# Layer 1 attention scores from VectorE dot products and a product with ones; leaky ReLU and softmax sums on ScalarE; a new order of all queues

### Which function is being tuned?

```python
def _gat(inp, adj_mask, W, a):
    h = inp @ W
    f1 = h @ a[:F_, 0]
    f2 = h @ a[F_:, 0]
    e = leaky_relu(f1[:, :, None] + f2[:, None, :], 0.2)
    if adj_mask is not None:
        e = where(adj_mask > 0, e, NEG_INF)
    return elu(softmax(e, axis=2) @ h)

# layer 1, on h = relu(layernorm(x)); x is (128, 128, 256)
out = relu(h @ mlp1_w + mlp1_b);           residual = out
out = elu(_gat(out, None, W_fc, a_fc)) + residual
out = relu(out @ mlp2_w + mlp2_b);         residual = out
out = elu(_gat(out, adj, W_hand, a_hand)) + residual
x = x + relu(out)
# layer 2: e = leaky_relu(ei + ej), mask, softmax, att @ Wh, elu;  x = x + ...
# layer 3: softmax(mask(q @ k.T / sqrt(64))) @ v, then @ wo.T + bo; x = x + ...
# layer 4: e = leaky_relu((h @ W1) @ (h @ W2).T), mask, softmax, @ (h @ W3), relu; x = x + ...
```

### What was edited?

The folded weights of layer 1 (`fa1_w`, `fa2_w`), their two folds, the products `f1` and `f2` (defined like each other, over 4 and 2 chunks of 128) and ScalarE's `rows` go. Instead the vectors `a_fc` and `a_hand` are loaded, repeated on all partitions, in place of the loads of the transposed `W_fc` and `W_hand`. VectorE multiplies each graph's `h` with each vector and accumulates (`dots`), puts one result on a diagonal (`diag`), and TensorE multiplies a matrix of ones with it (`s1`, `s2`); the other result is the bias of the leaky ReLU. All leaky ReLUs become one ScalarE activation (Prelu), and the softmax sums of all four layers are accumulated by the exponentials. Semaphores that two stages shared are split in two, the last three inputs share semaphores with the first three, and the step lists of four engines and `BANK_JOBS` are new throughout: later units' steps stand at other places among each other, and the last steps of units 6 and 7 in layer 4 alternate.

```diff
...
-        fa1_w, fa2_w, fah_w = sb("fa1_w", [P, HC, P], f32r), sb("fa2_w", [P, FC, P], f32r), sb("fah_w", [P, FC, P], f32r)
+        fah_w = sb("fah_w", [P, FC, P], f32r)
+        fc_a, hand_a = sb("fc_a", [P, 2, HID]), sb("hand_a", [P, 2, F])
...
-        f_plan = [("w_fcT", staged(bz[1], bt[0]), "a_fc", right_small[:, 0:HC * 2], fa1_w, HC, HC, 2),
-                  ("w_handT", staged(b3[0]), "a_hand", right_small[:, 16:16 + FC * 2], fa2_w, FC, FC, 2),
-                  ("w_l1T", staged(b3[1]), "a_l1", right_small[:, 32:32 + FC * 2 * HEADS], fah_w, FC, FC, 2 * HEADS),
+        right_small = sb("a_right", [P, FC * 2 * HEADS])
+        f_plan = [("w_l1T", staged(b3[1]), "a_l1", right_small[:, :], fah_w, FC, FC, 2 * HEADS),
...
+                    sp.dma_start(fc_a[:, :, :].rearrange("p k n -> p (k n)"),
+                                 ins["a_fc"].rearrange("(a n) -> a n", a=1).to_broadcast([P, 2 * HID])).then_inc(rows_loaded, 16)
...
-                def f1(u):
-                    psum = claim("f1", u)
-                    pe.wait_ge(S["m1_ready"], at(u, 2, 1))
-                    need_fold(u, "fa1")
-                    project_terms(psum, fa1_w, pair(a_mid, u), HC).then_inc(J["f1"].full, 1)
...
                 def s1(u):
                     psum = claim("s1", u)
-                    pe.wait_ge(*taken("f1", u))
-                    for g in range(G):
-                        r = slice(g * N, (g + 1) * N)
-                        last = nc.tensor.matmul(psum[:, r], ap(u)[:, r], aq(u)[:, r], start=True, stop=True)
-                    last.then_inc(J["s1"].full, 1)
+                    pe.wait_ge(S["a1_diag"], at(u, 1, 0))
+                    nc.tensor.matmul(psum[:, 0:T], ones[:, :], apt[u % A_UNITS][:, :], start=True, stop=True).then_inc(J["s1"].full, 1)
...
                     nc.tensor.matmul(pairs(psum[:, 0:T]), ident_bf[:, :], mask_gt[:, :].unsqueeze(1).to_broadcast([P, G, N]), start=True, stop=False)
-                    for g in range(G):
-                        r = slice(g * N, (g + 1) * N)
-                        last = nc.tensor.matmul(psum[:, r], ap(u)[:, r], aq(u)[:, r], start=False, stop=g == G - 1)
-                    last.then_inc(J["s2"].full, 1)
+                    nc.tensor.matmul(psum[:, 0:T], ones[:, :], apt[u % A_UNITS][:, :], start=False, stop=True).then_inc(J["s2"].full, 1)
...
-                def rows(u, which):
-
-                    name = ("f1", "f2")[which]
-                    act.wait_ge(*full(name, u))
-                    if (u, which) == (0, 0):
-                        act.wait_ge(consts_ready, 1)
-                    f = bank(name, u)[0:4, 0:T]
-                    nc.scalar.activation(ap(u), f, ACT.Identity, bias=row1[0:4, :], scale=row0[0:4, :])
-                    nc.scalar.activation(aq(u), f, ACT.Identity, bias=row0[0:4, :], scale=row1[0:4, :]).then_inc(J[name].taken, 1)
...
-                def scaled(u, which):
+                def lrelu(u, which):
                     name = ("s1", "s2")[which]
                     act.wait_ge(*full(name, u))
-                    nc.scalar.activation(at_(u), bank(name, u)[:, 0:T], ACT.Copy, scale=-SLOPE).then_inc(S["a_t_ready"], 1)
+                    for g in range(G):
+                        r = slice(g * N, (g + 1) * N)
+                        last = nc.scalar.activation(az[u % A_UNITS][:, r], bank(name, u)[:, r], ACT.Prelu, bias=a_src[u % A_UNITS][:, g:g + 1], alpha=SLOPE)
+                    last.then_inc(J[name].taken, 1)
 
                 def exp(u, which):
 
-                    act.wait_ge(S["a_z_max"], at(u, 2, which))
+                    act.wait_ge(S[f"a{which + 1}_z_max"], at(u, 1, 0))
                     for g in range(G):
                         z = az[u % A_UNITS][:, g * N:(g + 1) * N]
-                        last = nc.scalar.activation(z, z, ACT.Exp, bias=a_max[u % A_UNITS][:, g:g + 1], scale=-1.0)
-                    last.then_inc(S["a_exp"], 1)
+                        last = nc.scalar.activation(z, z, ACT.Exp, bias=a_max[u % A_UNITS][:, g:g + 1], accum_out=a_sum[u % A_UNITS][:, g:g + 1])
+                    last.then_inc(S[f"a{which + 1}_exp"], 1)
...
-                def b_scaled(u, g):
+                def b_lrelu(u, g):
                     act.wait_ge(*full("1s", u, g))
-                    nc.scalar.activation(bt[bs(u)][:, g, :], bank("1s", u, g)[:, :], ACT.Copy, scale=-SLOPE).then_inc(S["b_t_ready"], 1)
+                    nc.scalar.activation(bz[bs(u)][:, g, :], bank("1s", u, g)[:, :], ACT.Prelu, alpha=SLOPE).then_inc(J["1s"].taken, 1)
 
                 def b_exp(u, l, g):
 
-                    act.wait_ge(S["b_z_max"], at(u, 2 * G, (l - 1) * G + g))
+                    act.wait_ge(S[f"b{l}_z_max"], at(u, G, g))
                     src = bz[bs(u)][:, g, :] if l == 1 else bank("2s", u, g)[:, :]
                     for h in range(HEADS):
                         last = nc.scalar.activation(bz[bs(u)][:, g, h * N:(h + 1) * N], src[:, h * N:(h + 1) * N], ACT.Exp,
-                                                    bias=b_max[bs(u)][:, g, h:h + 1], scale=-1.0)
-                    last.then_inc(S["b_exp"] if l == 1 else J["2s"].taken, 1)
+                                                    bias=b_max[bs(u)][:, g, h:h + 1], scale=1.0 if l == 1 else -1.0,
+                                                    accum_out=b_sum[bs(u)][:, g, h:h + 1])
+                    last.then_inc(S[f"b{l}_exp"] if l == 1 else J["2s"].taken, 1)
...
-                def scaled_c(u):
+                def lrelu_c(u):
                     act.wait_ge(*full("3s", u))
-                    nc.scalar.activation(ct(u), bank("3s", u)[:, 0:T], ACT.Copy, scale=-SLOPE).then_inc(S["c_t_ready"], 1)
+                    nc.scalar.activation(cz(u), bank("3s", u)[:, 0:T], ACT.Prelu, alpha=SLOPE).then_inc(J["3s"].taken, 1)
...
-                def lrelu(u, which):
-                    name = ("s1", "s2")[which]
-                    dve.wait_ge(S["a_t_ready"], at(u, 2, which))
-                    nc.vector.scalar_tensor_tensor(out=az[u % A_UNITS][:, :], in0=bank(name, u)[:, 0:T], scalar=-1.0, in1=at_(u),
-                                                   op0=ALU.mult, op1=ALU.min).then_inc(J[name].taken, 1)
-                    dve.wait_ge(*taken(name, u))
-                    nc.vector.tensor_reduce(a_max[u % A_UNITS][:, :], pairs(az[u % A_UNITS][:, :]), AX, ALU.min).then_inc(S["a_z_max"], 1)
-
-                def total(u, which):
-                    dve.wait_ge(S["a_exp"], at(u, 2, which))
-                    link(nc.vector.tensor_reduce(a_sum[u % A_UNITS][:, :], pairs(az[u % A_UNITS][:, :]), AX, ALU.add))
-                    nc.vector.reciprocal(a_inv[u % A_UNITS][:, :], a_sum[u % A_UNITS][:, :]).then_inc(S["a_inv_ready"], 1)
+                def dots(u, which, g):
+                    if which == 0:
+                        dve.wait_ge(*taken("h1", u, g))
+                        if (u, g) == (0, 0):
+                            dve.wait_ge(rows_loaded, 32)
+                        h, a = ah[u % A_UNITS][:, g, :], fc_a
+                    else:
+                        dve.wait_ge(*taken("h2", u))
+                        if (u, g) == (0, 0):
+                            dve.wait_ge(rows_loaded, 32)
+                        h, a = ah2(u)[:, g, :], hand_a
+                    if g > 0:
+                        dve.wait_ge(S[f"a{which + 1}_dots"], at(u, G, g - 1))
+                    for k, f in ((1, a_dst), (0, a_src)):
+                        last = nc.vector.scalar_tensor_tensor(out=aE(u, k)[:, 0:a.shape[2]], in0=h, scalar=1.0, in1=a[:, k, :],
+                                                              op0=ALU.mult, op1=ALU.mult, accum_out=f[u % A_UNITS][:, g:g + 1])
+                    last.then_inc(S[f"a{which + 1}_dots"], 1)
+
+                def diag(u, which):
+                    dve.wait_ge(S[f"a{which + 1}_dots"], at(u, G, G - 1))
+                    for g in range(G):
+                        last = nc.vector.tensor_scalar(apt[u % A_UNITS][:, g * N:(g + 1) * N], ident[:, :], a_dst[u % A_UNITS][:, g:g + 1], None, ALU.mult)
+                    last.then_inc(S[f"a{which + 1}_diag"], 1)
+
+                def less_max(u, which):
+                    dve.wait_ge(*taken(("s1", "s2")[which], u))
+                    nc.vector.tensor_reduce(a_max[u % A_UNITS][:, :], pairs(az[u % A_UNITS][:, :]), AX, ALU.max, negate=True).then_inc(S[f"a{which + 1}_z_max"], 1)
+
+                def inverse(u, which):
+                    dve.wait_ge(S[f"a{which + 1}_exp"], at(u, 1, 0))
+                    nc.vector.reciprocal(a_inv[u % A_UNITS][:, :], a_sum[u % A_UNITS][:, :]).then_inc(S[f"a{which + 1}_inv_ready"], 1)
...
-                    nc.vector.tensor_reduce(b_max[bs(u)][:, g, :], four(bz[bs(u)][:, g, :]), AX, ALU.min).then_inc(S["b_z_max"], 1)
+                    nc.vector.tensor_reduce(b_max[bs(u)][:, g, :], four(bz[bs(u)][:, g, :]), AX, ALU.max, negate=True).then_inc(S["b1_z_max"], 1)
...
```

(103 more changed lines are left out.)

296 lines of the change are left out of this document (134 added, 162 removed), and 50 rows, old and new, of tables (BANK_JOBS, names).

### What did one profiled run look like?

The page is one execution under the profiler, slowest core; times in us unless marked ns, Lnnn a source line. Parts: engine busy times, 40 slices in busy tenths (PEclk is TensorE's granted clock), DMA queues, the critical chain, the costliest instruction groups (busy, mean ns, idle before and its releaser), DMA issues.

```text
span 388.2 us, 7403 instructions; the slowest of 8 cores (382.1 to 388.2 us)
## 1 busy us (share of the span) xinstructions
PE 359.3 (93%) x2704; PEld 325.4 (84%) x2704; DVE 297.5 (77%) x721; ACT 263.5 (68%) x612; POOL 113.6 (29%) x153
## 2 busy tenths in 40 slices
PE   6899999999999999999999999899999989779773
PEld 6898988988888988999998999888988989568662
DVE  4555969779759988699699599959998869862452
ACT  2555676796789668767994888588489656743332
POOL 1000311421414243325123233414432435240320
PEclk9769999999999999999999999999999999998897
DMA  5977200000000000000000000000000000000001
GB/s 145 296 97 259 82 0 2 0 3 2 1 2 1 2 3 0 2 0 2 3 1 2 2 29 0 1 3 29 0 2 2 29 1 30 25 3 0 29 0 54
DMA packets 12114, 11.03 MB, mean 28 GB/s; under 512 B 2992, under 2 KB 10800, under 8 KB 12080
## 3 DMA queue, kind: packets, MB, share of 16 engines
q1 hardware_dynamic: 12080, 10.57, 9.9%
HBM read 8.47 MB, written 2.10 MB: 27 GB/s over the span
## 4 chain that ended last, share of the span: by engine, by line
PE 57%; DVE 24%; ACT 8%; issue 5%; POOL 3%; DMA 2%; POOLq 0%; SPq 0%; DVEq 0%
PE bank L397 12%; PE bank L398 11%; PE bank L399 11%; PE bank L408 5%; DVE o L1061 3%; PE bank L443 2%; PE bank L612 2%; DMA bz_even<-in_w_mlp 2%; PE bank L422 2%; DVE a_in_hi_float L1060 2%; POOL b_rs L1265 2%; PE bank L423 2%; PE bank L674 2%; DVE b_st L1008 2%; PE bank L590 1%
## 5 line engine op out<-in xcount | busy, mean ns | idle before, releaser
L1278 POOL TENSOR_TENSOR az<-az,a_inv 128x256 f32<-128x256 f32 x16 | 10.2, 639 | 61.3 <-DVE a_inv L1054 61.2
L397 PE MATMUL bank<-fc_w_hi,a_mid_hi 128*128 128x512 f32 x64 | 26.1, 408 | 0.0
L398 PE MATMUL bank<-fc_w_lo,a_mid_hi 128*128 128x512 f32 x64 | 25.0, 391 | 0.0
L399 PE MATMUL bank<-fc_w_hi,a_mid_lo 128*128 128x512 f32 x64 | 25.0, 391 | 0.0
L1263 POOL TENSOR_TENSOR b_ve<-b_mv,eps_t 128x2 f32<-128x2 f32 x16 | 4.5, 282 | 64.5 <-DVE b_mv L1012 64.5
L1289 POOL TENSOR_TENSOR bz_even<-bz_even,b_inv 128x512 f32<-128x512 f32 x16 | 17.4, 1092 | 18.0 <-DVE b_inv L1140 10.5
L397 PE MATMUL bank<-a_in_hi,mlp_w_hi 128*128 128x256 f32 x64 | 19.8, 309 | 3.0 <-DVE a_in_lo L1035 3.0
L1289 POOL TENSOR_TENSOR bz_odd<-bz_odd,b_inv 128x512 f32<-128x512 f32 x12 | 13.1, 1101 | 31.3 <-DVE b_inv L1144 15.8
L729 ACT ACTIVATE o<-bank,mlp_b 128x256 f32<-128x256 f32 x32 | 13.5, 482 | 8.9 <-PE bank L399 8.7
L398 PE MATMUL bank<-a_in_lo,mlp_w_hi 128*128 128x256 f32 x64 | 19.4, 302 | 0.0
L399 PE MATMUL bank<-a_in_hi,mlp_w_lo 128*128 128x256 f32 x64 | 19.3, 302 | 0.0
(11 more groups left out here) (438 smaller groups left out, 1429.3 us busy)
## 6 DMA issues: line engine op xcount, KB each, us to landing
x<-in_x SPq DMA_DIRECT2D x8, 256.0 KB, 4.3
out<-x SPq DMA_DIRECT2D x8, 256.0 KB, 2.2
bz_even<-in_w_mlp SPq DMA_DIRECT2D x1, 512.0 KB, 7.2
bz_odd<-in_w_fcT SPq DMA_DIRECT2D x1, 512.0 KB, 7.9
bt_even<-in_w_fcT SPq DMA_DIRECT2D x1, 512.0 KB, 9.5
bpt_even<-in_w_fc SPq DMA_DIRECT2D x1, 512.0 KB, 9.0
bpt_odd<-in_w_fc SPq DMA_DIRECT2D x1, 512.0 KB, 9.6
bt_odd<-in_w_mlp SPq DMA_DIRECT2D x1, 512.0 KB, 9.2
```

The lines of the kernel that those rows point to most:

```text
L397: nc.tensor.matmul(psum, lhs[0], rhs[0], start=start, stop=False)
L398: nc.tensor.matmul(psum, lhs[0], rhs[1], start=False, stop=False)
L399: return nc.tensor.matmul(psum, lhs[1], rhs[0], start=False, stop=stop)
L1278: nc.gpsimd.tensor_tensor(z, z, spread(a_inv[u % A_UNITS][:, :]), ALU.mult).then_inc(S["a_norm"], 1)
```

### What were the times without the change?

| | |
|---|---|
| time, median of 3 | 388.49 us (388.37 to 388.52) |
| profiled execution, its own time | 390.26 us |
| its span, slowest core | 388.2 us (all cores 382.1 to 388.2) |
| busy, share of span | PE 359.3 us (93%), VectorE 297.5 (77%), ScalarE 263.5 (68%), GpSimd 113.6 (29%) |
| stretch 0 to 40 us, busy | PE 35.23, VectorE 21.70, ScalarE 19.91 |
| stretch 80 to 160 us, busy | PE 77.74, VectorE 66.22, ScalarE 63.11 |
| stretch 160 to 240 us, busy | PE 78.99, VectorE 69.05, ScalarE 63.57 |
| stretch 240 to 300 us, busy | PE 57.77, VectorE 52.33, ScalarE 44.73 |
| stretch 360 to 388 us, busy | PE 17.83, VectorE 11.26, ScalarE 8.09 |

### What happened to the run time?

The edit saved 3.0% of the run time.

| | before | after |
|---|---|---|
| time, median | 388.5 us | 377.46 us (377.17 to 378.26) |
| ratio after to before | | 0.9702 (95% interval 0.9654 to 0.9749) |
| profiled execution, its own time | 390.26 us | 377.17 us |
| its span, slowest core | 388.2 us | 375.4 us |
| TensorE busy, instructions | 359.3 us x2704 | 337.2 us x2536 |

The account below looks back on a forecast made before the run. The prediction took TensorE to bound the kernel's middle, with chains binding in the last 50 us. It summed 388.5 - 17.5 (TensorE) + 1.5 (new waits) - 4 (the end) = 368.5 us, and predicted 368 us, range 359 to 377.

Parts of the forecast that it names:

- TensorE bounds the middle: Middle of the kernel: TensorE busy 78 to 79 of every 80 us, so work leaving it takes 17.5 us off the path.
- The size of the TensorE terms: Layer 1: f1 and f2 products 11.5 us, two folds 5.5 us counted as about 4, ones products 2 us.
- the discount for the start: Start of the kernel: the two folds take 5.5 us, counted as about 4 because other work there waits on transfers.
- VectorE: mis-sized: VectorE: roughly 52 us removed, dot products about 35 and diagonals about 7 added, leaving it 10 lower, about 78% busy.
- the waits: New waits, with the chain h, dots, diagonal, ones product some 3 us longer per unit: 1.5 us taken back.
- ScalarE: rightly held to have room: ScalarE loses rows and scaled copies, gains Prelus and accumulating, which no row priced; it has room in the middle.
- The end: Last 50 us, bound by chains: each softmax loses a VectorE sum and a scaled copy, units 6 and 7 alternate: 4 us.
- The rival: ScalarE: Prelu and Exp need different tables, up to 64 loads, 82 us, giving about 405 us; chance of slower 0.05.

### Why was the prediction right about the direction and wrong about the size?

**Main cause.** The kernel became 11 us faster (388.5 to 377.46 us) above all because the softmax sums left VectorE for the exponentials on ScalarE. Putting those sums back, with all the rest of the change kept, took the kernel to 393.18 us, 15.7 us slower than with them moved and slower than before the change. Leaving them out of the kernel before, with nothing else changed, gave 382.94 against 388.68 us. A good part of the gain that was missing went into the dot products, which filled VectorE again: cut to 16 columns, with all their instructions and waits kept, they let the time fall to 372.13 us, 5.3 us less. What left TensorE, where I had put nearly all of the gain at its full price, was worth a part of it: 1.0 and 2.7 us for 7.7 us of work where it was tried. At these two rates the 22.1 us that left it come to 3 to 8 us, an estimate.

**The step that failed: TensorE bounds the middle, so work taken from it comes off the time at its full price (17.5 us).** Cutting products f1 and f2 in the kernel before (they made layer 1's score vectors) down to one chunk each took 7.7 us of work from TensorE and 1.0 us from the time (387.79 against 388.8 us; 0.6 to 3.3 by the 95% interval of the ratio). With the VectorE sums left out as well, the same cut was worth 2.7 us (380.25 against 382.94). The reading behind the step was the busy share of 78 to 79 of 80 us. This is the timeline of TensorE in the kernel before (start us, us, engine, line, operation):

```profile
99.76 0.28 PE L422 MATMUL bank<-a_in_hi,fa_w 128*128 128x256 f32 x1
99.88 0.28 PE L423 MATMUL bank<-a_in_lo,fa_w 128*128 128x256 f32 x1
100.00 0.28 PE L422 MATMUL bank<-a_in_hi,fa_w 128*128 128x256 f32 x1
100.12 0.28 PE L423 MATMUL bank<-a_in_lo,fa_w 128*128 128x256 f32 x1
```

A product starts every 0.12 us, but each is drawn 0.28 us long, so a wait of up to 0.16 us behind a product shows as busy, and a longer one looks 0.16 us shorter. Adding up the distances between starts, and counting as work no more than the near-lowest distance (the lowest fifth) of the same kind of product, gives for 80 to 160 us of the kernel before 70.3 us of work and 9.5 of gaps, where the busy share left 2.3. This is an estimate, and it moves by some 0.4 us with the choice of the distance that counts as work. By it TensorE was 88% full there, not 97%. The same reckoning over the whole span shows where the saving went: with `f1` and `f2` cut short the work is about 7 us less, and the gaps are about 5 us longer. That the product behind such a gap waits for a step of another engine fits this, but was not followed gap by gap. The Trainium skill, Perfetto Trace Analysis, section Identifying the Most-Contended Engine, says that the matmul busy share is no good measure of how close TensorE is to its limit, and names the busy share of the weight loads as one of two better ones. This trace agrees: weight loads, the second engine figure of the row below, are busy for 69.98 of the same 80 us, close to the 70.3. The reason it gives, that pipelined products look smaller in a trace, is not what this trace shows, where a product of 0.12 us is drawn 0.28 us long.

```profile
80.00:160.00 80.00, 77.74 (x582) 69.98 (x581) 66.22 (x148) 63.11 (x152) 25.88 (x29) 1.00 0.00 1
```

**The size of the TensorE terms was about right.** The two products with the matrix of ones that build a unit's scores took 0.43 us in one attention, where I had 0.5 and the four products before took 0.64. TensorE's busy time fell by 22.1 us, and I had counted 19 gone before the discount for the start. What failed was their worth.

**VectorE: mis-sized, and its weight misjudged.** I had VectorE lose 52 us, gain 42 (35 of dot products, 7 of diagonals), and took 1.5 us for the waits. It gained 57 us (42.5 of products, 5.2 of accumulator reads, 9.3 of diagonals; 49.4 us of busy time, as bars overlap) and ended 7.3 us below before, not 10, on a span shorter by 12.8. The columns of the dot products alone cost 5.3 us, where I had 1.5 for all new waits.

**ScalarE: rightly held to have room.** The prediction had no price for reading the accumulated sums. There are 176 such reads of about 0.2 us, 37.2 us added up, but most of each lies under an exponential: without them ScalarE is busy for 14.1 us less and the kernel takes 376.94 us, 0.5 us less, within the scatter. So the move of the sums traded one VectorE reduction of 0.68 us in a tight queue for four reads that hold ScalarE up by about 0.1 us each. Between the kernel with the sums back on VectorE and the kernel after, VectorE's busy time is 28.5 us less and ScalarE's 12.2 us more.

**The end.** I had 17.5 us from TensorE, mostly in the steady middle, and 4 from the last 50 us. It was the other way: up to layer 2's ELU (its last activation) of unit 5 of the 8 units the kernel was ahead by 3.8 us (272.56 against 276.34), and 9.0 of the 12.8 us of span came after it. Which part of that is the shorter softmax chain and which is the new order of the last units was not separated.

**The rival.** The other side was that Prelu and Exp need different tables on ScalarE, so that up to 64 loads of 1.28 us between them would bring about 405 us. The trace after has one table load, as before, so it did not happen. (The groups of Prelus are 40, not the 32 of the prediction.)

**What stays open.** With both the reads and the dot products' columns out, the kernel took 371.71 us, still nearly 4 us above the 368 forecast, in line with a TensorE saving worth a part of its price. The new lists with all the old operations put back took 424.35 us, but those operations were placed by hand, so this says little of the order; how fast the new operations are in the old order was not tried. The sums that were put back also stand in lists that were made without them, so part of the 15.7 us can be the places they got. Whether they cost time by filling VectorE's queue or by lengthening each softmax was not separated: VectorE is then busy for 187.5 of the 200 us from 40 to 240 us, against 175.3, and TensorE's waits that end with a VectorE step grow from 10.0 to 14.4 us between 40 and 300 us, which both would bring. The move of the leaky ReLU's minimum from VectorE (20.9 us of instructions) to Prelu, and the folds and transposed weights that left the start, had no run of their own. The single effects (15.7, 5.3, 1.0 to 2.7 us) are each measured around one kernel and don't add up to the 11.

### What carries over to other kernels?

Where several engines hand small steps to each other in fixed lists, price a saving by a run that leaves the work out, not by the busiest engine's share: here 7.7 us of TensorE work were worth 1.0 us in one kernel and 2.7 in another. Read TensorE's fullness from the distance between starts, or from the weight loads, and not from the busy digits. Moving work from the fuller elementwise queue to the emptier one can pay even where a third engine is the busiest: 25.8 us off VectorE's busy time gave 5.7 us, a rate like that of TensorE's. Price what it costs there by how much later the next instruction starts, and not by adding up bars: 37.2 us of reads were 14.1 us of busy time.

### What was not expected of the hardware?

**A dot product of two SBUF inputs can take twice its time beside a GpSimd instruction.** The two groups of products of 512 columns have one shape and nearly one median, but 736 and 910 ns as means. Their durations (min/median/max ns, first and last start) in the kernel after are

```profile
L1022 DVE SCALAR_TENSOR_TENSOR a_in_lo_float<-ah,fc_a x16: 654/692/1496, 24.3 to 245.9; 128x512 f32<-128x512 f32 x16
L1022 DVE SCALAR_TENSOR_TENSOR a_in_hi_float<-ah,fc_a x16: 681/689/1757, 24.9 to 246.5; 128x512 f32<-128x512 f32 x16
```

Of the 32, the 20 that overlap no GpSimd instruction average 688 ns; five of the 12 that overlap one take 1,496 to 1,757 ns, and the other seven 654 to 693. One case among the products of 256 columns, median 422 ns:

```profile
65.07 0.80 POOL L1264 TENSOR_TENSOR az<-az,a_inv 128x256 f32<-128x256 f32 x1 [0.33 <-DVE a_inv L1038]
...
65.33 0.83 DVE L1022 SCALAR_TENSOR_TENSOR a_in_hi_float<-ah,hand_a 128x256 f32<-128x256 f32 x1
```

The product ends 0.3 us after GpSimd's multiplication does. The Trainium skill, SBUF — State Buffer, section Terms, says that VectorE and GpSimd arbitrate for one pair of ports, held by an instruction to its end, the other being blocked; the trace agrees. Which overlaps cost is regular in it: each of the ten products, five of either width, that started while GpSimd was in an instruction over 256 or more columns ended 0.28 us (256 columns) or 0.55 us (512 columns) after that instruction did, while those that had started before the GpSimd instruction, or that overlapped only GpSimd instructions over 2 columns, took their usual time. This put 42.5 us in place of the 35 that the median durations give.

**The accumulated output is a second instruction on both engines**: 0.08 us on VectorE, behind products of 512, 256 and (in the run with short products) 16 columns alike, and 0.19 to 0.23 us on ScalarE, where all stood behind exponentials of 128 columns and held up the next instruction by about 0.1 us.
